# Moving a third of the mix stage's edge gathers into the graph stage

**Profiler page.** The page is one execution under the profiler, slowest core; times in us unless marked ns, Lnnn a source line. Parts: engine busy times, 40 slices in busy tenths (PEclk is TensorE's granted clock), DMA queues, the critical chain, the costliest instruction groups (busy, mean ns, idle before and its releaser), DMA issues. The chain is left out here.

```text
span 2361.2 us, 33093 instructions
## 1 busy us (share of the span) xinstructions
PE 1819.2 (77%) x10036; PEld 1376.7 (58%) x10036; DVE 1126.6 (48%) x3037; ACT 556.2 (24%) x1043; POOL 867.0 (37%) x930
## 2 busy tenths in 40 slices
PE   1215888868878777777875399999999986888885
PEld 0113666535555555545544278888888875777775
DVE  5331333346555555555553344464455453444444
ACT  1221232222222122222221112212222223222221
POOL 3224777757777777777777200000000000000000
PEclk9999999979888899988887699999999997999998
DMA  3335555523433333333333412112111101111111
GB/s 106 118 114 177 150 147 150 150 82 110 119 117 117 115 115 117 116 118 116 112 104 110 134 44 79 43 44 75 54 43 53 68 22 54 35 35 35 35 35 35
DMA packets 128152, 212.63 MB, mean 90 GB/s; under 512 B 16079, under 2 KB 98419, under 8 KB 127859
## 3 DMA queue, kind: packets, MB, share of 16 engines
q0 software_dynamic: 39936, 109.11, 16.1%
q1 hardware_dynamic: 88179, 103.08, 13.1%
HBM read 166.89 MB, written 45.23 MB: 90 GB/s over the span
## 5 line engine op out<-in xcount | busy, mean ns | idle before, releaser
L821 POOL DMA_INDIRECT ring<-table_dram,stage x624 | 609.9, 977 | 218.0 <-issue 177.6
L1601 PE MATMUL psF<-h_split,w_ih 128*128 128x500 f32 (+1 forms) x1872 | 421.3, 384 | 3.0 <-DVE h_split L1470 3.0
L1601 PEld LDWEIGHTS psF<-h_split,w_ih 128*128 128x128 f32 x1872 | 342.8, 190 | 68.4 <-DVE h_split L1470 3.4
L1170 PE MATMUL psG<-oh,ring 128*128 128x64 f16 x2496 | 111.3, 203 | 186.4 <-DMA ring<-table_dram,stage 186.2
L1170 PEld LDWEIGHTS psG<-oh,ring 128*128 128x128 f16 x2496 | 100.2, 104 | 248.4 <-issue 170.6
L492 POOL DMA_INDIRECT kv_ring<-table_dram,kv_stage x208 | 201.8, 970 | 69.6 <-issue 59.7
L1904 PE MATMUL psF<-z_split,e 128*128 128x500 f32 (+1 forms) x624 | 178.9, 434 | 55.2 <-DVE z_split L1836 55.2
L1144 PE MATMUL psF<-x1T,w 128*128 128x500 f32 (+1 forms) x416 | 208.6, 635 | 0.2 <-ACT x1T L888 0.2
L1156 PE MATMUL psN<-w,ffh 128*125 128x256 f32 x800 | 204.6, 413 | 0.0
L1915 PE MATMUL psN<-e,hg 128*125 128x256 f32 x800 | 185.3, 379 | 0.0
L1904 PEld LDWEIGHTS psF<-z_split,e 128*128 128x128 f32 x624 | 127.2, 211 | 83.3 <-issue 56.9
(11 more groups left out here) (182 smaller groups left out, 2452.5 us busy)
## 6 DMA issues: line engine op xcount, KB each, us to landing
root_dram<-root SPq DMA_DIRECT2D x50, 250.0 KB, 2.8
root_tile<-root_dram SPq DMA_DIRECT2D x12, 1000.0 KB, 5.3
ring<-table_dram,stage POOLq DMA_INDIRECT x624
xin<-in_x SPq DMA_DIRECT2D x10, 625.0 KB
xn_dram<-xnb SPq DMA_DIRECT2D x10, 625.0 KB
table_dram<-xhl SPq DMA_DIRECT2D x10, 625.0 KB
xng<-xn_dram SPq DMA_DIRECT2D x12, 500.0 KB
s_dram<-yb SPq DMA_DIRECT2D x12, 500.0 KB
```

The lines of the kernel that those rows point to most:

```text
L821: pool.indirect_dma_start(out=ring[:, r, c, :], out_offset=None, in_=io["table_dram"][:, :], in_offset=bass.IndirectOffsetOnAxis(ap=stage[ ...
L1170: last = nc.tensor.matmul(psG[:, s % 2, k * W:(k + 1) * W], ring[:, s % RING, c, cut:cut + P], oh[:, s % OH, c, :], start=(c + part == 0), ...
L1601: last = nc.tensor.matmul(psF[:, pos % F, 0:n], w_ih[:, wp, k, x * DH + m * P:x * DH + (m + 1) * P], h_s[:, xp, k, 0:n], start=(k == 0 and ...
```

**Starting point.**

| what | value |
|---|---|
| median of three runs | 2367.57 us |
| profiled execution, span | 2361.2 us |
| PE busy | 1819.2 us (77%) |
| DVE busy | 1126.6 us (48%) |
| ACT busy | 556.2 us (24%) |
| POOL busy | 867.0 us (37%) |
| gathers of the mix stage, first to last start | 482.1 to 1314.6 us |
| first matmul of the graph stage | 1350.88 us |

**Task.**

```python
# N = 6250 nodes, D = 256, 106250 edges sorted by dst (each node also has an edge to itself)
xn  = layernorm(x)
agg = segment_sum(xn[src], dst, N)                        # gather of a row per edge, then sum by node
h   = relu(agg @ W_rel + b_rel + xn @ W_root)             # 256 -> 512
i, f, g, o = split(h @ W_ih.T + b_ih + b_hh)              # 512 -> 4 * 512, f is not used
gnn = (sigmoid(o) * tanh(sigmoid(i) * tanh(g))) @ W_fc + b_fc
mix = linear-attention block of xn (q, k, v, two layer norms, 256 -> 1024 -> 256)
x   = x + gnn + mix
x   = x + two-expert FFN block of layernorm(x)
```

**Change tried.** The mix stage does 8 supergroups per iteration instead of 12 (four E places fall away, one moves). The other 52 go to the graph stage, with a ring, one-hots and PSUM banks of its own: 12 in the body of group 0, then 4 in each of ten bodies. To make room, `psX3` is folded into `psN3`, and `hx` loses its second buffer. Bases are clamped so that a supergroup adds only to groups whose sums are not yet read; edges that this leaves outside their window are flagged for the general path. Semaphores are allocated for the whole kernel and cleared once behind the mix stage, and the several counters for "statistics taken" become one, `beat`.

```diff
-SGI = (NSG - KV_SG) // (GROUPS + 1)
+SGI = 8
+GNN_SG = KV_SG + SGI * (GROUPS + 1)
+GNN_FIRST = 12
+GNN_STEP = 4
+GNN_STEPS = (NSG - GNN_SG - GNN_FIRST) // GNN_STEP
...
+def summed_before(g):
+    if g <= 1:
+        return GNN_SG
+    if g - 2 < GNN_STEPS:
+        return GNN_SG + GNN_FIRST + GNN_STEP * (g - 2) - LAG
+    return NSG
+
+def open_groups():
+    cuts = [0] + [summed_before(g) for g in range(GROUPS + 1)]
+    return [(g, cuts[g], cuts[g + 1]) for g in range(GROUPS + 1) if cuts[g] < cuts[g + 1]]
...
         def sem(ctx, name):
-            return ctx.enter_context(nc.semaphore(name))
+            handle = nc.alloc_semaphore(name=name)
+            ctx.callback(retired.append, handle)
+            return handle
+        def clear_retired():
+            nc.clear_and_free_semaphores(retired)
+            retired.clear()
+            nc.all_engine_barrier()
...
+        clear_retired()                                   # between mix and rest
...
+            for g, a, b in open_groups():                 # set_up, GpSimd
+                last = pool.memset(nopen[:, a:b], -float(g * GN))
+            step(nc.vector.tensor_tensor(nbase[:], nbase[:], nopen[:], ALU.min))
...
-            step(nc.vector.scalar_tensor_tensor(out=outside[:], in0=dst_rel[:, 0:NCH], scalar=float(W), in1=outside[:],
-                                                op0=ALU.is_ge, op1=ALU.mult))
+            step(nc.vector.tensor_scalar(far[:], dst_rel[:, 0:NCH], -(W - 1) / 2, None, ALU.add))
+            step(nc.vector.tensor_tensor(far[:], far[:], far[:], ALU.mult))
+            step(nc.vector.scalar_tensor_tensor(out=outside[:], in0=far[:], scalar=W * W / 4, in1=outside[:],
+                                                op0=ALU.is_gt, op1=ALU.mult))
...
 def mix_order(ns, first=False, last=False):
-    plan = """t0 E ln20 t1 E ln21 w10 q0 w11 E norm20 norm21 qphi0 q1 w12 E qphi1 den0 w13 out0 E
+    plan = """t0 ln20 t1 E ln21 w10 q0 w11 E norm20 norm21 qphi0 q1 w12 qphi1 den0 w13 E out0
               w14 den1 divide0 w15 E divide1 w16 w17 E residual0 residual1 out1 wo0 wo1 wo_sum0 E wo_sum1 ln10
-              w20 E ln11 norm10 norm11 w21 E w2_sum0 w22 E w23 E w2_sum1"""
+              w20 ln11 norm10 norm11 w21 E w2_sum0 w22 w23 E w2_sum1"""
...
 def gnn_phase(...):
+        ring = sb(ctx, "gnn_ring", [P, RING, CPS, 2 * D], F16)
+        stage = sb(ctx, "gnn_stage", [P, 2, RING * CPS], I32)
+        oh = sb(ctx, "gnn_oh", [P, OH, CPS, W], F16)
-        hx = sb(ctx, "hx", [P, 2, GN])
+        hx = sb(ctx, "hx", [P, GN])
-        psN = psum(ctx, "psN3", [P, 2, 2, D])
-        psX = psum(ctx, "psX3", [P, 2, K2, 2 * P])
+        psN = psum(ctx, "psN3", [P, 2, 2 * D])
+        psG = psum(ctx, "gnn_psG", [P, 2, 512])
...
+                for s in range(m * edges // HM, (m + 1) * edges // HM if m < HM else 0):
+                    out = out + [("ag", s), ("hot", s), ("add", s)]
...
+            def gather(turn, n, count):                   # GpSimd
+                pool.wait_ge(staged, count)
+                for r in range(RING):
+                    pool.wait_ge(ag_ready, PRE + turn + r + 1 - RING)
+                    pool.sem_inc(beat, 1)
+                    for c in range(CPS):
+                        pool.indirect_dma_start(out=ring[:, r, c, :], ...).then_inc(gathered[r], 16)
+            for n in range((NSG - GNN_SG) // RING):
+                if n:
+                    pool.wait_ge(ag_ready, PRE + n * RING - RING)
+                pool.tensor_copy(stage[:, n % 2, :], src_t[...]).then_inc(staged, 1)
+                gather(n * RING, n, n + 1)
...
+            body(0, GS, 0, GNN_FIRST, first=True)         # VectorE; TensorE alike
+            with dve.Fori(1, GNN_STEPS + 1) as g:
+                body(g, GS, GNN_FIRST + (g - 1) * GNN_STEP, GNN_STEP)
+            for turn in range(NSG - GNN_SG, NSG - GNN_SG + LAG):
+                add_window(turn, (turn - LAG) % 2, load_bases(turn, 1)[0])
+            for g in range(GNN_STEPS + 1, GROUPS):
+                body(g, GS, NSG - GNN_SG + LAG)
...
+            def sum_edges(turn, s, count):                # TensorE: the 16 matmuls of one supergroup
+                pe.wait_ge(oh_ready, PRE + turn + 1)
+                pe.wait_ge(ag_added, PRE + turn + LAG - 1)
+                pe.wait_ge(gathered[s % RING], count * (16 * CPS))
```

More of the change, by code:

```diff
@@ L73 @@
 PRE = 16
-assert NSG == KV_SG + SGI * (GROUPS + 1) and SGI % RING == 0 and SGI % 2 == 0 and KV_SG - NSUB == LEAD and NSUB % NORM_U == 0 and N < BIG
+assert NSG == GNN_SG + GNN_FIRST + GNN_STEP * GNN_STEPS and GNN_STEPS < GROUPS - 1 and GNN_STEP == RING
+assert GNN_FIRST % RING == 0 and SGI % RING == 0 and SGI % 2 == 0 and KV_SG - NSUB == LEAD and NSUB % NORM_U == 0 and N < BIG
+def summed_before(g):
[7 more added lines that the diff above has]
+    return [(g, cuts[g], cuts[g + 1]) for g in range(GROUPS + 1) if cuts[g] < cuts[g + 1]]
 class Chain:
@@ L131, in psum @@
             return ctx.enter_context(nc.psum_tensor(name, shape, F32))
+        retired = []
         def sem(ctx, name):
-            return ctx.enter_context(nc.semaphore(name))
+            handle = nc.alloc_semaphore(name=name)
[5 more added lines that the diff above has]
+            nc.all_engine_barrier()
         xn_dram, s1_dram, x2_dram = io["xn_dram"], io["s1_dram"], io["x2_dram"]
+        beat = sem(whole, "beat")
         accT = sb(whole, "accT", [P, K2, ACC])
@@ L145, in gps_layer @@
         iota_w = sb(edgew, "iota_w", [P, W])
+        dst_rel = sb(edgew, "dst_rel", [P, NCH + LEAD * CPS])
+        base_i = sb(edgew, "base_i", [P, LAG + NSG], I32)
         with ExitStack() as mixw:
             xnT = sb(mixw, "xnT", [P, K2, NPAD])
-            dst_rel = sb(mixw, "dst_rel", [P, NCH + LEAD * CPS])
-            base_i = sb(mixw, "base_i", [P, LAG + NSG], I32)
             qdiv = sb(mixw, "qdiv", [P, K2, P])
@@ L174, in gps_layer @@
             cols = sb(gnnw, "gnn_cols", [P, 7 * DH // P])
-            rest_phase(nc, io, sb, psum, sem, accT, src_t, iota_w, flag_i, w_rel, w_ih, w_fc, cols)
-            gnn_phase(nc, io, sb, psum, sem, accT, ident, zsum, z_mv, w_rel, w_ih, w_fc, cols, s1_dram, x2_dram)
+            rest_phase(nc, io, sb, psum, sem, beat, accT, src_t, iota_w, flag_i, w_rel, w_ih, w_fc, cols)
+            gnn_phase(nc, io, sb, psum, sem, beat, accT, ident, src_t, dst_rel, base_i, iota_w, zsum, z_mv, w_rel, w_ih, w_fc,
+                      cols, s1_dram, x2_dram)
         edgew.close()
@@ L194, in set_up @@
         nbase = sb(ctx, "nbase", [P, NSG])
+        nopen = sb(ctx, "nopen", [P, NSG])
+        far = sb(ctx, "far", [P, NCH])
         outside = sb(ctx, "outside", [P, NCH])
@@ L202, in set_up @@
         low_ready = sem(ctx, "low_ready")
+        open_ready = sem(ctx, "open_ready")
         base_ready = sem(ctx, "base_ready")
@@ L225, in _ @@
                                base=0, pattern=[[-1, P]], channel_multiplier=1).then_inc(made, 1)
+            for g, a, b in open_groups():
+                last = pool.memset(nopen[:, a:b], -float(g * GN))
+            last.then_inc(open_ready, 1)
             pool.memset(accT[:, 0, :], 0.0)
@@ L240, in _ @@
             dve.wait_ge(base_ready, 1)
+            dve.wait_ge(open_ready, 1)
+            step(nc.vector.tensor_tensor(nbase[:], nbase[:], nopen[:], ALU.min))
             step(nc.vector.memset(base_i[:, 0:LAG], 0))
@@ L258, in _, with norm_phase @@
             step(nc.vector.tensor_copy(flag_i[:], anyall[:]))
-def norm_phase(nc, io, sb, psum, sem, xnT, accT, ident, xn_dram, wkv, bkv, wo, w_root, headm):
+def norm_phase(nc, io, sb, psum, sem, beat, xnT, accT, ident, xn_dram, wkv, bkv, wo, w_root, headm):
     U = NORM_U
@@ L356, in body @@
                 step.wait()
-                dve.sem_inc(stats_taken, 1)
+                dve.sem_inc(beat, 1)
                 for j in range(U):
@@ L817, in body @@
                         pool.wait_ge(ag_ready, PRE + g * SGI + s + 1 - RING)
-                        pool.sem_inc(slot_taken, 1)
+                        pool.sem_inc(beat, 1)
                         for c in range(CPS):
@@ L1071, in _ @@
             body(GROUPS, TAIL, last=True)
-            for turn in range(NSG - KV_SG, NSG - KV_SG + LAG):
+            for turn in range(GNN_SG - KV_SG, GNN_SG - KV_SG + LAG):
                 add_window(turn, (turn - LAG) % 2, load_bases(turn, 1)[0])
@@ L1177, in _, with rest_phase @@
             body(GROUPS, TAIL, last=True)
-def rest_phase(nc, io, sb, psum, sem, accT, src_t, iota_w, flag_i, w_rel, w_ih, w_fc, cols):
+def rest_phase(nc, io, sb, psum, sem, beat, accT, src_t, iota_w, flag_i, w_rel, w_ih, w_fc, cols):
     WINS = -(-N // W)
@@ L1218, in _ @@
                     pool.wait_ge(idx_ready, s + 1)
-                    pool.sem_inc(rest_begun, 1)
+                    pool.sem_inc(beat, 1)
                     for c in range(CPS):
@@ L1291, with gnn_phase @@
 PARTS = ((0, 0), (0, 1), (1, 0))
```

(123 more changed lines are left out.)

23 lines of the change are left out of this document (8 added, 15 removed).

**Outcome.** Faster: a run takes 7.4% less time than it did.

The changed kernel takes 2193.29 us, the median of four runs (2188.41 to 2193.41), against 2367.7 us before (four runs, 2365.35 to 2370.03). The ratio is 0.926, with a 95% interval of 0.9245 to 0.9271: 174 us, or 7.4%, faster. The profiled execution spans 2191.6 us.

The account below looks back on a forecast made before the run. It took GpSimd's gathers to bound the mix stage before, and TensorE after, with GpSimd close behind. From 2367.6 us it took off 180 for the mix stage and added 61 elsewhere: 2249 us, between 2195 and 2305.

Parts of the forecast that it names:

- a gain of 180 us: Mix stage: 165 us from iterations 13 us shorter, over 12.8 iterations, plus 15 us for the clock.
- a fuller TensorE may be granted more; for that I add 15 us: Mix stage: TensorE's granted clock, 0.87 before, may rise when it idles less, a gain of 15 us.
- The iteration of 51 us: Mix stage: an iteration with eight supergroups takes 51 us, 13 less than before, with TensorE the bound.
- 48 us of TensorE's work at the old clock: Mix iteration: 750 us less 154 idle and 33 of edge matmuls leaves 563 us, or 48 us per iteration.
- 3 us of waits for other engines: Mix iteration: some waits for the VectorE chain should appear, taking it from 48 to 51 us.
- 33 us for the edge matmuls: Graph stage: TensorE is full, so the 52 moved supergroups cost their whole time, 0.63 us each.
- 15 us of waits in the first body: Graph stage, first body: 64 us of gathers beside some 48 us of other matmuls leave about 15 us of waiting.
- 8 us for the gate chain: Graph stage: VectorE's added edge work amid the gate chain, and lost slack of `hx` and a PSUM bank, cost 8 us.
- Set-up and barrier: Outside the mix and graph work: set-up adds about 2 us and the barrier about 3 us.
- the 61 us forecast: Outside the mix stage: 61 us given back in all, from graph stage, set-up and barrier.

**Why the prediction was wrong: the cause was right, one term was far too small.**

The forecast was 2249 us, between 2195 and 2305; 2193.3 us were measured. The direction and the main cause held, and the gain came out at 174 us instead of 119. Almost the whole difference lies in the mix stage, for which a gain of 180 us was forecast and which gained 225.6.

**Main cause of the measured outcome.** In the mix stage GpSimd's gathers set the pace: 5.3 us for each supergroup of four gathers, 64 us for the twelve of an iteration, while TensorE was busy for 49.7 us of them and waited 14.0 us for gathers. With eight supergroups GpSimd needs 43.0 us, no more than TensorE takes with its work and its other waits, and the iteration fell from 63.7 to 45.6 us, the stage from 849.8 to 624.2 us. That this is the cause is shown by leaving four of twelve supergroups' gathers out of the kernel before, with all of TensorE's and VectorE's work left in place: the iteration took 48.4 us and the kernel 2175.7 us. With GpSimd slowed by memsets in the changed kernel, the iteration went back up to 73.7 us and the kernel to 2539.7 us.

**The step that failed: "a fuller TensorE may be granted more; for that I add 15 us".** The direction was right, the size was not. The granted clock over ten iterations rose from 0.87 to 0.99, and the matmuls other than the edges' took 370.7 us where the same ones had taken 412.5 us. That is 4.2 us per iteration, and over the 12.8 iterations of the forecast about 54 us instead of 15. The edge matmuls, too, were shorter one by one, which is 0.6 us per iteration, or 8 us. With 54 in place of 15 the forecast would have been 2210 us.

The clock of 0.87 was in the profile before the change, and it says roughly what could come back. If busy time goes as one over the mean granted clock, the 412.5 us of ten iterations hold 412.5 x (1 - 0.87) = 54 us that a full clock would give back; 42 us came, at 0.99. This is an estimate and no bound, since the mean clock is taken over idle time as well. It fits the changed kernel with GpSimd slowed by memsets too, where the same matmuls took 430.0 us at 0.85: the three products of busy time and clock (before, after, slowed) are 359, 367 and 366 us.

That the clock follows the idle time, and is not a matter of the gathers' memory traffic, was shown from both sides. From the kernel before to the changed one the traffic stayed (115 and 114 GB/s) while TensorE's idle share fell from 22% to 8% and the clock rose. With GpSimd slowed by memsets in the changed kernel the traffic was 70 GB/s, the idle share 34% and the clock 0.85, and a w1 matmul (128x500 f32) took 689 ns against 610. This case agrees with the Trainium skill, page "TensorE: Matmul & The Clock Gate", section "HAM oscillation — how this bites in real kernels", which describes a kernel whose waits for DMA let the array fall back to its low clock before each batch of matmuls.

**The iteration of 51 us.** It was the sum of 48 us of TensorE's work at the old clock and 3 us of waits for other engines that would come to light; with the 15 us for the clock spread over the iterations it was 49.8 us. Measured were 45.6. The waits came to 3.6 us (35.6 us in ten iterations, for sums and copies on VectorE and ScalarE), so that term held. The 48 us were about 1 us too many before any clock came in: TensorE was busy for 588.0 us of the 750 us that were read, and so idle for 162 and not 154, and over ten iterations its work with a third fewer edge matmuls is (497.4 - 28.3) / 10 = 46.9 us. The clock brought these to 42.1. Of the 4.2 us between forecast and measurement the clock is about 3.6, the work 1.1, and the waits take back 0.5.

**The graph stage: 33 us for the edge matmuls, 15 us of waits in the first body, 8 us for the gate chain.** Forecast 56 us, measured 46. The edge matmuls cost about what was forecast: the ten later bodies grew by 2.3 us each for 4 x 0.63 us, with TensorE busy throughout. VectorE's extra work in the gate chain cost nothing in them, and where it did cost something, in the first body, it took the place of the forecast waits for gathers; so the 8 us were too much.

**The first body: right size by luck, half the mechanism.** It grew by 23.7 us, where 7.6 us of edge matmuls and 15 us of waits for gathers had been forecast. But TensorE waited only 0.7 us for gathers and 9.7 us for VectorE, whose one-hots and window adds were written behind the cell, tanh and split steps of the gate chain. Its clock also fell from 0.93 to 0.86, and the busy time grew by 13.6 us, 6 us more than the edge matmuls account for. Gathers were the second bound right behind: with three of four gathers left out for eight of its twelve supergroups the kernel took 5.3 us less, with VectorE's edge steps moved ahead of the cell steps 1.6 us less, neither of them clear of the 5 us over which the changed kernel's runs spread, and with both 20.6 us less (2172.7 us). A list of waits names the bound that ended last; the one just under it is not in the list, and taking away the first alone shows it.

**Set-up and barrier.** 2 and 3 us were forecast. Set-up grew by 2.6 us, norm and kv by 1.4, rest by 1.4, and the stages behind the graph stage, whose code was hardly changed, by 4.6 us. The cause of these last 4.6 us is open, and it is probably not the change: 4.0 of them stand in the last stage (394.2 us before, 398.2 after, from its first load to the end), and the kernel before with a third of the mix gathers left out, which changes nothing there, took 398.0 us for it as well. That everything outside the mix stage came to 56 us, near the 61 us forecast, is in part luck: the graph stage cost 10 us less than forecast, the rest 5 us more.

**What to carry to other kernels.**

Where a slow issuing engine paces a stage and another stage leaves it idle, moving its work gains until the next engine sets the pace (here 18 of the 21 us per iteration that GpSimd gave up), and it costs only the consumer's own work in the second, as long as the gathers fit beside the consumer's time there. The sixteen gathers of a later body, some 20 us, hid fully beside 48 us; the 48 gathers of the first, some 60 us, did not hide beside its 66 us. When waits are taken away from TensorE, price the clock as well: a granted clock of 0.87 over a stage is an estimated 13% of its matmul time, and here it was worth about a quarter of the stage's gain. Before mending a wait, work out what the next bound would be; here each of two edits was worth next to nothing alone and 16 to 21 us together.

**What the runs showed of the hardware.**

The same 128x500 matmuls of the mix stage took 643 ns on average at a mean granted clock of 0.87 (before), 610 at 0.99 (after), 598 at 0.99 (before, with a third of the gathers left out) and 689 at 0.85 (after, GpSimd slowed). The traffic was 115, 114, 107 and 70 GB/s and TensorE's idle share 22%, 8%, 9% and 34%: they were long where the idle share was high, whatever the traffic. The 12 ns, or 2%, between 610 and 598 are not explained by this.

In the kernel before GpSimd started its gathers of 128 rows 1.25 us apart, 0.95 us each and a gap of 0.30 us, while the DMA engines' share in the mix stage was 0.39:

```profile
1302.12 0.95 POOL L821 DMA_INDIRECT ring<-table_dram,stage  x1 [0.30 <-issue]
1303.37 0.94 POOL L821 DMA_INDIRECT ring<-table_dram,stage  x1 [0.30 <-issue]
```

A 128x512 f32 memset on GpSimd took 528 ns, and when each waited for the one before they started 0.68 us apart.
